# Token shift moved from TensorE to DMA in a six-layer attention and MLP kernel, with both seams of a layer rearranged

## The diff under test

The shift is made by DMAs inside SBUF: three for each tile of attention (into `xc`) and three for each group of the MLP (into a new buffer `fxs`), all issued by SyncE on the queue that also loads the weights. TensorE then does one plain 128-column transpose of a tile, and the 64 swapped columns are a second, narrower read of it by ScalarE and by VectorE. At the end of attention, group 0 of the MLP is normalised and part of its first matmul done between the last steps. At the end of the MLP, the rotary tables and the first tile of the next layer are prepared.

```diff
             def transpose_x(l, t):
-                pe.wait_ge(S("a_xc"), l * COPIES + t + 1)
-                mm(TB[0:64, 0, 0:XW], xc[:, 0:64], identw[:, :])
-                mm(TB[64:128, 0, 0:XW], xc[:, 64:128], shiftw[:, :]).then_inc(S("a_xT"), 1)
+                pe.wait_ge(xc_loaded, (l * TILES + t + 1) * 16 * PARTS)
+                pe.transpose(TB[:, 0, 0:P], xc[:, :], ident[:, :]).then_inc(S("a_xT"), 1)
...
             def evac_x(l, t, par):
                 act.wait_ge(S("a_xT"), l * TILES + t + 1)
-                act.activation(xs_hi[:, par, :], TB[:, 0, 0:XW], ACT.Copy).then_inc(S("a_xhi"), 1)
+                act.activation(xs_hi[:, par, P:XW], TB[:, 0, 0:SEQ], ACT.Copy)
+                act.activation(xs_hi[:, par, 0:P], TB[:, 0, 0:P], ACT.Copy).then_inc(S("a_xhi"), 1)
...
             def split_x(l, t, par):
-                dve.tensor_tensor(xs_lo[:, par, :], TB[:, 0, 0:XW], xs_hi[:, par, :].bitcast(fp32), ALU.subtract).then_inc(S("a_xlo"), 1)
+                dve.tensor_tensor(xs_lo[:, par, P:XW], TB[:, 0, 0:SEQ], xs_hi[:, par, P:XW].bitcast(fp32), ALU.subtract)
+                dve.tensor_tensor(xs_lo[:, par, 0:P], TB[:, 0, 0:P], xs_hi[:, par, 0:P].bitcast(fp32), ALU.subtract).then_inc(S("a_xlo"), 1)
...
+            def token_shifted(dst, src, loaded):
+                straight, moved = slice(0, DM // 2), slice(DM // 2, DM)
+                sp.dma_start(dst(slice(0, P), straight), src(slice(0, P), straight)).then_inc(loaded, 16)
+                for b in range(2):
+                    sp.dma_start(dst(slice(SEQ * b + 1, SEQ * b + SEQ), moved),
+                                 src(slice(SEQ * b, SEQ * b + SEQ - 1), moved)).then_inc(loaded, 16)
+            def shifted_tile(l, t):
+                hold(sp, S("a_xT"), l * TILES + t)
+                token_shifted(... xc ..., ... xf, tile t ..., xc_loaded)
+            def shifted_group(l, g):
+                hold(sp, S("f_xn"), l * GROUPS + g)
+                token_shifted(... fxs ..., ... xf, group g ..., fxs_loaded)
+            def layer(l, last=False):
+                hold(sp, S("f_res"), l * GROUPS)
+                shifted_tile(l, 2)
+                hold(sp, S("f_y"), l * GROUPS)
+                load_mlp_weights(l)
+                with sp.Fori(3, TILES) as t:
+                    shifted_tile(l, t)
+                hold(sp, S("a_res"), l * OUTS + 2 * GT + 1)
+                shifted_group(l, 0)
+                if not last:
+                    hold(sp, S("a_y"), (l + 1) * OUTS)
+                    load_attn(l + 1)
+                hold(sp, S("tab_crossed"), l + 1)
+                hold(sp, S("tab_direct"), l + 1)
+                load_scales(l if last else l + 1)
+                hold(sp, S("a_res"), (l + 1) * OUTS)
+                with sp.Fori(1, GROUPS) as g:
+                    shifted_group(l, g)
+                hold(sp, S("f_res"), l * GROUPS + 1)
+                shifted_tile(l + 1, 0)
+                if not last:
+                    shifted_tile(l + 1, 1)
...
-                def shifted(g):                      # TensorE
-                    mm(dst[:, :, 0:64], ident[:, :], xg[:, :, 0:64], stop=False)
-                    mm(dst[:, :, 64:DM], shift[:, :], xg[:, :, 64:DM], start=False).then_inc(S("f_xs"), 1)
...
-                run_steps(pe, l, step, first_group)
-                heads_out((l + 1) * UNITS, 1)
+                run_steps(pe, l, step, {2: (first_norm, first_hidden), 3: (second_hidden, None)})
+                heads_out((l + 1) * UNITS, 1, YL)
...
-                shifted_next(1)
-                with pe.Fori(0, GROUPS - 2) as g:
+                hidden(0, (2,))
+                transposed(1)
+                hold(pe, S("a_res"), (l + 1) * OUTS)
+                project_out(0)
+                with pe.Fori(1, GROUPS - 1) as g:
                     hidden(g)
                     transposed(g + 1)
-                    project_out(g, lambda: shifted_next(g + 2))
+                    project_out(g)
                 hidden(GROUPS - 1)
-                project_out(GROUPS - 1)
+                project_out(GROUPS - 1, lambda: transpose_x(l + 1, 0))
...
                 def stats_tokens(g):                 # VectorE
-                    dve.wait_ge(S("f_xs"), G + 1)
+                    dve.wait_ge(fxs_loaded, (G + 1) * 16 * PARTS)
                     for t in range(GT):
-                        m = dve.bn_stats(fst[:, t, :], FX[:, P * t:P * t + P])
+                        m = dve.bn_stats(fst[:, t, :], fxs[:, t, :])
...
+                build_table(l + 1, 2, "tab_crossed")
                 gate(GROUPS - 1)
+                split_x(l + 1, 0, 0)
+                build_table(l + 1, 0, "tab_direct")
                 add_out(GROUPS - 1)
```

More of the change, by code:

```diff
@@ L16 @@
 OUTS = UNITS + 1
-COPIES = TILES + 1
+PARTS = 3
 XW = P + SEQ
@@ L35 @@
 C_B2 = C_B1 + 2 * len(HJ)
-C_S = C_B2
-C_END = C_S + 4 * DH
+C_END = C_B2
 def gated_flamingo_kernel(nc, x, ctx, mask, g_xattn, g_ffn, W_q, b_q, W_k, b_k, W_v, b_v, W_o, b_o,
@@ L105, in gated_flamingo_kernel @@
         wm_loaded = sem("wm_loaded")
+        scales_loaded = sem("scales_loaded")
+        xc_loaded = sem("xc_loaded")
+        fxs_loaded = sem("fxs_loaded")
         stored = sem("stored")
@@ L146, in gated_flamingo_kernel @@
         xs_lo = sb("xs_lo", [P, 2, XW], fp32r)
+        fxs = sb("fxs", [P, GT, DM])
+        scales = sb("scales", [P, 4, DH])
         sq = sb("sq", [P, 2, 2, HH, DH])
@@ L174, in gated_flamingo_kernel @@
         gelu_first = sb("gelu_first", [1, 1])
-        ATTN_DMAS, MLP_DMAS = 8, 12
-        CONST_DMAS = 23
+        ATTN_DMAS, SCALE_DMAS, MLP_DMAS = 2, 6, 12
+        CONST_DMAS = 18
         def vec(a):
@@ L196, in gated_flamingo_kernel @@
         RB = banks[:, 6:8, :]
+        YL = banks[:, 1, 0:DM]
         FX = banks[:, 0, :]
@@ L220, in _ @@
                 load(wx[:, n, :], w)
[L221 to L224, removed]
             load(causal[:, :], c_causal)
@@ L246, in _, with load_attn @@
                     sp.dma_start(ctxs[:, p, :], ctx_d[:, bass.ds(2 * i + p + 2, 1), :]).then_inc(ctx_loaded[p], 16)
-            with sp.Fori(0, DEPTH) as l:
+            def load_attn(l):
                 one = bass.ds(l, 1)
-                def load_attn(dst, src):
-                    sp.dma_start(dst, src).then_inc(wa_loaded, 16)
+                sp.dma_start(wcur[:, C_QKV:C_WO], Wqkv[one, :, :].rearrange("l p n -> (l p) n")).then_inc(wa_loaded, 16)
+                sp.dma_start(wcur[:, C_WO:C_W1].rearrange("p (r n) -> p r n", n=DM),
+                             Wo[one, :, :].rearrange("l (r p) n -> (l p) r n", p=P)).then_inc(wa_loaded, 16)
@@ new lines, in load_scales, with load_scale @@
+            def load_scales(l):
+                one = bass.ds(l, 1)
+                half = DH // 2
+                def load_scale(dst, src):
+                    sp.dma_start(dst, src).then_inc(scales_loaded, 16)
+                for n, a in enumerate((q_scale, k_scale)):
+                    load_scale(scales[:, n, :], a[one, :].partition_broadcast(P))
+                    load_scale(scales[:, 2 + n, 0:half], a[one, half:DH].partition_broadcast(P))
+                    load_scale(scales[:, 2 + n, half:DH], a[one, 0:half].partition_broadcast(P))
@@ L253, in load_mlp, with load_mlp_weights @@
+            def load_mlp_weights(l):
+                one = bass.ds(l, 1)
                 def load_mlp(dst, src):
                     sp.dma_start(dst, src).then_inc(wm_loaded, 16)
[L257 to L268, removed]
@@ L270, in _ @@
-                hold(sp, S("f_y"), l * GROUPS)
                 load_mlp(wcur[:, C_W1:C_W2], W1[one, :, :].rearrange("l p n -> (l p) n"))
@@ L282, in _ @@
                 load_mlp(wcur[HID - 256:HID - 255, C_W2 + 2 * DM:C_LN], b2[one, :])
+            def token_shifted(dst, src, loaded):
[6 more added lines that the diff above has]
+                hold(sp, S("a_xT"), l * TILES + t)
+                token_shifted(lambda p, d: xc[p, d],
+                              lambda p, d: xf[p, bass.ds(t + 1, 1), d].rearrange("p one d -> p (one d)"), xc_loaded)
+            def shifted_group(l, g):
+                hold(sp, S("f_xn"), l * GROUPS + g)
+                token_shifted(lambda p, d: fxs[p, :, d],
+                              lambda p, d: xf[p, bass.ds(GT * g + 1, GT), d], fxs_loaded)
+            def layer(l, last=False):
[20 more added lines that the diff above has]
+                    shifted_tile(l + 1, 1)
+            load_attn(0)
+            load_scales(0)
+            hold(sp, S("shifted_cleared"), 2)
+            hold(sp, S("x_out"), TILES)
+            shifted_tile(0, 0)
+            shifted_tile(0, 1)
+            with sp.Fori(0, DEPTH - 1) as l:
+                layer(l)
+            layer(DEPTH - 1, last=True)
             with sp.Fori(0, GROUPS) as g:
@@ L299, in _ @@
             pool.memset(xv[:, :, :, :, :, :], 0.0).then_inc(S("v_cleared"), 1)
+            for shifted in (xc[:, :], fxs[:, :, :]):
```

(86 more changed lines are left out.)

53 lines of the change are left out of this document (17 added, 36 removed).

## The program it belongs to

```python
def shift_tokens(t):                       # second half of the features comes from the token before
    a, s = jnp.split(t, 2, -1)
    s = jnp.pad(s, ((0, 0), (1, 0), (0, 0)))[:, :-1]
    return jnp.concatenate([a, s], -1)

x = x + tanh(g_xattn) * cross_attention(layernorm(x), ctx)      # local windows of 32
h = layernorm(x)
for i in range(6):
    h = attn_layer(shift_tokens(h), Wqkv[i], qs[i], ks[i], Wo[i]) + h   # 16 heads of 64, l2norm, rotary
    h = ffn_layer(shift_tokens(h), ...) + h                             # layernorm, W1, gelu gate, W2
x = x + tanh(g_ffn) * h
```

## Baseline

| | |
|---|---|
| median of 3 runs | 3717.18 us (3715.82 to 3720.64) |
| the profiled execution's own time | 3708.03 us |
| its span in the profile | 3706.2 us |
| busy share: TensorE (PE), VectorE (DVE), ScalarE (ACT), GpSimd (POOL) | 92%, 83%, 54%, 74% |
| two steps of the attention loop (1351.81 to 1366.22 us, two units) | 14.41 us |
| one group of the MLP loop (1436.94 to 1445.36 us) | 8.42 us |
| statistics of a group: four bn_stats, four bn_aggr, then POOL, then four normalisations | 0.89, 0.38, then 0.23 and 1.03, then 1.37 us |
| shifting matmuls of a group: two issues of rows from 1439.32 to 1440.28 us | 0.96 us |

### Profiler output for the unedited kernel

The page is one execution under the profiler, slowest core; times in us unless marked ns, Lnnn a source line. Parts: engine busy times, 40 slices in busy tenths (PEclk is TensorE's granted clock), DMA queues, the critical chain, the costliest instruction groups (busy, mean ns, idle before and its releaser), DMA issues.

```text
span 3706.2 us, 119370 instructions
## 1 busy us (share of the span) xinstructions
PE 3417.7 (92%) x46324; PEld 2798.4 (76%) x46324; DVE 3076.3 (83%) x4952; ACT 2005.4 (54%) x3948; POOL 2753.6 (74%) x1889
## 2 busy tenths in 40 slices
PE   4776999998999998999998999998999998999998
PEld 3654788887788877788877788877788877788876
DVE  4887999985999985999985999985999985999985
ACT  2343566653566653566653566653566653566653
POOL 2333888883888883888883888883888883888882
PEclk8787999999999999999999999999999999999998
DMA  1001000001000001000001000001000001000000
GB/s 42 7 7 33 1 0 0 0 0 30 1 0 0 0 0 30 1 0 0 0 0 30 1 0 0 0 0 30 1 0 0 0 0 30 1 0 0 0 0 23
DMA packets 41696, 25.21 MB, mean 7 GB/s; under 512 B 18317, under 2 KB 40081, under 8 KB 40849
## 3 DMA queue, kind: packets, MB, share of 16 engines
q1 hardware_dynamic: 41616, 23.99, 2.3%
HBM read 21.88 MB, written 2.10 MB: 6 GB/s over the span
## 4 chain that ended last, share of the span: by engine, by line
PE 66%; DVE 13%; ACT 12%; issue 6%; POOL 1%; DVEq 1%; SPq 0%; DMA 0%; ACTq 0%; POOLq 0%
PE banks L574 48%; PE banks L706 10%; PE banks L695 7%; DVE t L1039 6%; ACT prob L486 6%; ACT sq L482 5%; PE banks L628 1%; DVE x_l L946 1%; DVE x_nm L933 1%; PE banks L819 1%; DVE xf L1055 0%; DVE x_v L923 0%; DVEq L1055 0%; PE banks L651 0%; DVE banks L1030 0%
## 5 line engine op out<-in xcount | busy, mean ns | idle before, releaser
L364 POOL TENSOR_TENSOR rinv<-rinv,neghalf 128x16 f32<-128x16 f32 x384 | 1123.5, 2926 | 31.9
L374 POOL TENSOR_TENSOR qk<-t,rinv 128x1024 f32<-128x1024 f32 x384 | 731.8, 1906 | 30.1
L478 ACT ACTIVATE sq<-banks 128x512 f32<-128x512 f32 x384 | 229.6, 598 | 923.9 <-PE banks L574 923.9
L574 PE MATMUL banks<-wqkv_hi,xs_hi 128*128 128x512 f32 (+1 forms) x1536 | 597.2, 389 | 29.7 <-DVE t L1039 15.4
L1024 DVE TENSOR_TENSOR t<-banks,tab 128x1024 f32<-128x1024 f32 x384 | 470.3, 1225 | 162.8 <-ACT sq L482 162.4
L356 POOL TENSOR_TENSOR sq<-sq 128x512 f32<-128x512 f32 x384 | 491.8, 1281 | 57.7 <-ACT sq L482 55.8
L574 PE MATMUL banks<-wqkv_hi,xs_lo 128*128 128x512 f32 (+1 forms) x1536 | 525.2, 342 | 0.0
L574 PE MATMUL banks<-wqkv_lo,xs_hi 128*128 128x512 f32 (+1 forms) x1536 | 524.8, 342 | 0.0
L1030 DVE TENSOR_TENSOR banks<-banks,tab 128x1024 f32<-128x1024 f32 x384 | 469.7, 1223 | 0.2
L1039 DVE TENSOR_TENSOR t<-banks,t 128x1024 f32<-128x1024 f32 x384 | 467.9, 1218 | 1.0
L706 PE MATMUL banks<-ident,qk 128*128 128x128 f32 x3072 | 437.8, 281 | 11.5 <-POOL qk L374 11.5
(11 more groups left out here) (125 smaller groups left out, 6605.0 us busy)
## 6 DMA issues: line engine op xcount, KB each, us to landing
wcur<-in_L_ffn_Wqkv_dram SPq DMA_DIRECT2D x6, 1536.0 KB, 6.4
wcur<-in_L_ffn_Wo_dram SPq DMA_DIRECT2D x6, 512.0 KB, 7.3
xr<-in_x_dram SPq DMA_DIRECT2D x4, 512.0 KB, 6.4
ctxs<-in_ctx_dram SPq DMA_DIRECT2D x32, 64.0 KB, 1.7
out_dram<-xr SPq DMA_DIRECT2D x8, 256.0 KB, 2.4
wcur<-in_L_ffn_W_dram SPq DMA_DIRECT2D x6, 341.0 KB
wcur<-in_L_ffn_W_dram SPq DMA_DIRECT2D x6, 128.0 KB
wcur<-in_L_ffn_b_dram SPq DMA_DIRECT2D x30, 0.5 KB
```

The source lines that it names most:

```text
L364: pool.tensor_tensor(rinv[:, k, :, :], rinv[:, k, :, :], neghalf[:, :].rearrange("p (a b) -> p a b", a=2), ALU.pow).then_inc(S("a_rinv"), 1)
L374: pool.tensor_tensor(qk[:, k, :, :, :], t1[:, k, :, :, :], rinv[:, k, :, :].unsqueeze(3).to_broadcast([P, 2, HH, DH]), ALU.mult).then_inc( ...
L478: act.activation(sq[:, k, 0, :, :], src[:, 0, :].rearrange("p (h d) -> p h d", d=DH), ACT.Square).then_inc(S("a_sq_q"), 1)
L574: return pe.matmul(dst, a, b, start=start, stop=stop, skip_group_check=True)
```

## Forecast, written ahead of the run

The attention loop was taken as paced by TensorE and VectorE in turn. Minus 5, 4 and 1, plus 7.4, near minus 2.6 us a layer, 16 in six, and 6 for last layer and start: 3695 us, range 3650 to 3735.

## Measured

| | before | after |
|---|---|---|
| median, us | 3715.82 (3711.40 to 3720.64, 5 runs) | 3734.61 (3734.08 to 3740.10, 5 runs) |
| span of the profiled execution, us | 3706.2 | 3731.5 |

What follows compares the result with a forecast made beforehand.

Steps and rivals of the forecast that it cites:

- the tail shortens by about 3 us: From attention to MLP: the end of attention gets about 3 us shorter, set against the delay of group 1's shift.
- with tile and tables ready it saves about 4 us a layer: From MLP to attention: the first projection, 4 us after the MLP's last matmul, starts sooner, saving about 4 us a layer.
- I expect 0.17 us per pair of steps, 5 us a layer: Attention loop: plain transposes free up to 0.35 us of TensorE, but VectorE limits the gain to 0.17 us per pair.
- I expect 1 us a layer: MLP loop: 0.96 us of shifting goes, but a one-buffer cycle of 4.7 us plus the DMA leaves 1 us a layer.
- The strongest way to end slower: MLP loop: a DMA of 5 us or more makes the cycle 9.7 us, giving 3748 us; chance of slower 0.23.
- the late group: Attention to MLP: group 1's shift queues behind weights and scales, its transposes about 16 us after the residual, before 6.9.
- a lowered clock: From attention to MLP: 1 us a layer more, for a clock lowered after the idle time.

## Looking back

### Why the prediction was wrong

The forecast was 3695 us, faster by some 20; the kernel took 3734.6 and was slower than the 3715.8 of the kernel before (ratio 1.0061, 1.0048 to 1.0073). The range, 3650 to 3735, just reaches the measured time, and the direction is wrong.

**The main cause of the slowdown is that the token shift of the MLP's group 1 stands in one DMA queue behind the next layer's weights and scales.** From the last residual of attention to the transposes of group 1 a layer took 15.76 us instead of 7.03, in five layers, and that is 44 us. With the eight loads issued behind that shift and nothing else changed, the stretch fell to 8.63 us and the kernel from 3734.6 to 3708.5 us, below the kernel before. With only the six small scale loads out of the way the stretch was still 13.8 us and the kernel took 3728.3 us: the 2 MB of weights alone are enough for most of the delay.

This loss the forecast had seen: it put the transposes 16 us behind the residual, by a shift that waits behind weights and scales, and they came at 15.8. What failed is the other side of the sum: all four gains that were set against it fell short, and the first turned into a loss.

- *"the tail shortens by about 3 us"*, the end of attention with group 0 of the MLP worked in between its last steps. This is the step that failed most, and the forecast gave no row for it: the last four steps grew by 1.3 us a layer (28.19 to 29.53). VectorE takes the statistics of group 0 7.2 us earlier than before, counted from the residual with which these steps begin, and that puts off its last sum of squares by 1.4 us. The inverse deviations still wait on GpSimd behind the last unit's products and the split of W1, so VectorE sits idle for 5.00 us in front of the normalisation, with all that follows queued behind it. Counted in the same way, the normalisation ended at 15.1 us before, and at 16.1 in the changed kernel. With the inverse deviations moved ahead of that split alone it started 2.5 us earlier but took 2.8 us instead of 1.1 and ended at 15.3; the four steps took 28.25 us and the kernel 3728.9. The three ends and the three lengths (28.19, 29.53, 28.25) go together: the early start of the statistics buys nothing while the normalisation does not end earlier.
- *"with tile and tables ready it saves about 4 us a layer"*, from MLP to attention. From the transposes of group 7 to the next projection only 1.0 us a layer was won: 2.5 us at the start, and 1.5 us lost ahead of it. The gap behind the last matmul was taken for waiting on data. Its length, 3.07 us in the changed kernel, is about that of the jump back of TensorE's layer loop, whose branch takes 3.48 us in the median in the trace before and 3.41 in the one after. With this loop written out the gap was 0.47 us and the kernel took 3724.6 us. And the rotary tables, now built ahead of the last addition, took 2.28 and 2.44 us beside GpSimd's split of the weights, and 1.22 and 1.21 in the last layer, which has no split; with them the last addition came 1.2 us later than in the last layer.
- *"I expect 0.17 us per pair of steps, 5 us a layer"*, from the plain transposes in the attention loop. The direction was right and the size off: 3.6 us over 56 steps, 0.13 us a pair. The forecast named what limits it, VectorE's chain up to the exponential, and the exponential now starts 0.03 us behind that chain; that VectorE took the limit over sooner than reckoned is read from the timeline and not tested.
- *"I expect 1 us a layer"*, in the MLP loop. It gave nothing: 8.45 us a group against 8.42. The cycle of normalisation, DMA and statistics through one buffer was named, at 4.7 us plus 3 to 4 for the DMA; it took 4.3 plus 4.1 from issue to statistics, and this fills the period. By the forecast's own 4.7 us a DMA of 3.7 was already enough to leave no gain. With a second buffer a group took 7.54 us and the kernel 3714.4. This is a gain that did not come and not a part of the loss: from group 1 to group 7 took 50.7 us, and 50.6 before.

The strongest way to end slower was looked for in a DMA of 5 us or more in the MLP cycle, for 3748 us. The DMA took 4.1 us there, and the kernel ended slower without it. Added up per layer, the forecast had -5, -4 and -1 against +7.4, which is the late group less the shorter tail, 6 to 7, and 1 for a lowered clock. Measured were -3.6, -1.0 and 0.1 against +10.0 (+8.7 for the late group and +1.3 for the tail) and -0.3 at the start of attention: 5.2 us longer instead of 2.6 shorter, close to 8 us a layer apart. The 1 us for the clock does not show in the MLP loop of the changed kernel: in layer 1 the first pass, begun at the lower level of the clock, took 9.84 us, but the next two took 7.54 and 7.99, and the three together 25.37, three times the 8.45 of the cycle. With the second buffer there is no such slack, and there the first pass took 8.83 us, 1.3 more than the 7.54 of the others: the term had the right size and was hidden behind the cycle.

What the change got right stands in the run with the loads behind the shift, a second buffer and the inverse deviations moved, all three together: the same idea took 3675.8 us, 1.1% less than the kernel before.

### What to carry to other kernels

Moving work from the busiest engine to a DMA queue makes that queue part of the critical path: list everything else that is issued on it, in order, and put the transfer that someone waits for ahead of bulk loads that nobody needs yet. A transfer that refills the buffer its consumer has just freed makes a cycle whose length is latency plus processing; compare that with the period before counting a gain, and add a second buffer where it is close. An idle gap at the end of a long loop is not all waiting for data: look at the loop's own branch before promising what ready inputs will bring.

### What the runs showed of the hardware

- A jump back over the body of the layer loop is dear on TensorE: 3.41 us in the median, and 0.21 us for the short loop of attention steps; the last pass of the layer loop, which does not jump, took 0.08. With the layer loop written out, the gap between MLP and attention fell from 3.07 to 0.47 us. The Trainium skill, "Runtime: NRT & Kernel Launch", section "Instruction fetch mechanics", has the rule that agrees with it: a taken branch whose target lies outside the prefetched instructions must fetch them by DMA first.
- VectorE's instructions that read and write only SBUF got longer while GpSimd worked: four normalisations 2.84 instead of 1.11 us with GpSimd's split of W1 beside them, and each of two table instructions 2.28 to 2.44 us instead of 1.21. It can go the other way: in the kernel before, GpSimd's subtraction began 0.29 us behind VectorE's table of twice the width, and it was GpSimd that took 4.23 us instead of 2.36. The Trainium skill, "SBUF — State Buffer", section "Who interferes with whom", says that VectorE and GpSimd share a pair of SBUF ports, that a VectorE instruction with two inputs in SBUF contends with a GpSimd instruction that reads SBUF, that `tensor_scalar` can contend too, and that the order of issue decides who blocks; these rows agree.
- A shift of a group inside SBUF, 254 KB in three DMAs in runs of 256 bytes, took 4.14 us from the first issue to the start of its reader, of which issuing took 2.6. Behind 2 MB of weights in the same queue the same three took 8.27 us to their reader (1409.82 to 1418.09) and 5.1 to issue.
- The granted clock of TensorE was 0.62 over the idle stretch from 1408.3 to 1423.7 us, in which it was busy for 1.05 us, and 0.50, the lower of its two levels, over the 2.3 us behind it. There four transposes took 1.12 us; at 1433.56, at a granted clock of 1.00, they took 0.60. With two buffers, where TensorE is busy throughout, the pass of the MLP loop behind that gap took 8.83 us at 0.83 in the mean, and 7.54 at 1.00. In the changed kernel the cycle through one buffer hid this. What the lower clock costs in the last steps of attention no run separates.
